# A transformer decoder stack on eight cores: fillers and 32-row strips on TensorE, a shorter weight chain, mixtures in two banks, and a new order

## The chip, the cores and the metric

One Trainium2 chip, all 8 cores. Each core handles 2 of the 16 sequences; nothing is exchanged. The time is that of the slowest core, in microseconds of device time for one execution. Engines: TensorE (PE; its weight loads are PEld), VectorE (DVE), ScalarE (ACT), GpSimd (POOL), SyncE (SP, which here only issues DMAs). Each works through its own queue in order.

## The reference

`x` and `ctx` are 16 x 128 tokens x 128 features. Four layers, each with self attention, cross attention and a feed-forward part, most with a pre-norm:

```
L0  rope attention, 16 heads of 8, causal | retention-like product | butterfly MLP:
      h = gelu(butterfly_up(x @ W_exp + b_exp) + up_bias); x += butterfly_down(h) @ W_con + ...
L1  Fourier filter with a fractal dimension taken from sequence 0 + an error-correcting code
    | masked cross attention | top-2 of 8 linear experts
L2  relative-position attention: softmax((q+u) k^T + skew((q+v) rel^T)) | relu cross attention
    | attention and a top-2 mixture of 8 linear experts from one norm
L3  geodesic attention: weights exp(-3.2 ln(...angle of cosine)) | single-head attention
    | top-2 of 8 MLP experts, 128 -> 512 -> 128
```

A butterfly is nine sparse stages on 512 features. Seven act inside blocks of 128, two across blocks; both butterflies are applied to the weights, not to the tokens.

## The kernel before

Two own sequences are lanes 0 and 1. Lane 2, the head lane, holds the first 8 tokens of sequence 0 and runs only layer 0: its result gives the fractal dimension, a chain of small operations (`fractal`), and from that the filter matrix `circ`, which both other lanes need to begin layer 1.

Every stage of a lane is a generator that issues instructions for one engine and yields. `interleave` walks a string of `ORDER` for each engine; each digit lets one generator take a step (0, 1, 2 are the lanes; for TensorE 3 is `up_stages`, 4 `down_stages`, 5 the position table, 6 `fractal`, 7 `lift_weights`, 8 `bias_stages`). So the strings set the order on each engine, and semaphores hold an instruction until its data is there.

PSUM: each lane has a bank `own`; the four banks of `core` are shared by both lanes' scores, and `Holder.take` makes TensorE wait until the last reader has taken a bank; `aside` is one more.

- Up chain: the 512 columns of `W_exp` pass seven stages, each four products on TensorE into `aside` and one copy on ScalarE (`up_copies`), then two stages across blocks on VectorE (`up_cross`), then four transposes. `bias_stages` and `up_bias_cross` send one bias column through the same stages a second time.
- Down chain: GpSimd does the cross stages of `W_con` (`down_cross`), then seven rounds of four products and a copy on VectorE (`down_copies`).
- Attention (`attention`): heads are 8 features, so the keys are spread: `spread_keys` multiplies the keys by a mask `head_of` into `kX`, 4 groups of 4 heads, 512 columns each. `scores` is a product of all 128 rows per group. VectorE takes the row maximum and subtracts it (`shift_scores`, two operations per group), TensorE transposes, ScalarE takes the exponential (`exponentials`), TensorE multiplies by the values (`values_of`, on 32-column strips), transposes back, VectorE divides.
- Relative attention: eight position products go to DRAM (`write`) and are read back skewed (`read`), in two planes; VectorE adds them to the scores (`relative_scores`).
- Linear mixtures: `linear_experts` writes four experts into `own`, VectorE adds them to x one by one, then the other four, then the gates' product for the biases.
- MLP mixture: `mlp_hidden` for four experts, `mlp_out` for the four, twice.

Of the kernel before, what the change touches and what calls it, by code (L numbers as in the profile page):

```python
# [35 lines left out]
LATER_PIECES = 3  # L43
STAGES_OF = {0: 1, INNER_STAGES: 1, 1: 2, INNER_STAGES + 1: 2, 3: 4, INNER_STAGES + 3: 4}
# [16 lines left out]
        "12031111304003230101041022511111000001010101011001110111000001111010000101100",  # L61
    "sync":
        "12110100010",
    "tensor":
        "210130111111310123001111100000130001200804201804183420343222122222228284823282401452021211706007"
        "677161701170171070710101111010110111110100101000010010010010101011011010111101000000000111111110"
        "111111000001011010010110010111111001000101001000000011100101110101111010010000010001100110010011"
        "110000011111011011010010101000100010101001010101010101010",
    "vector":
        "201121200111110011112229910000200090119028022511183011582201101252092051202044804822458022288282"  # L70
        "588822252666661271176177077077767677777777017707011111110100000011101111100010100010111111111101"
        "011111000101110001110000010000000000011001100001111111111110001101101010000001111111100000011111"
        "001000100011000001011000111110101110010110101010101100110100011100001000011011101011011110101000"
        "001101100000001011110011111000000111100011011101001011110000000100111011000001011000011110000101"
        "0",
    "scalar":
        "103121131130100000310333222222231012210151040455415010055551510101111100010010010111101101100000"
        "001111111001100000111110010001101000001110111000001110110001101100010111011100101000101001010010"
        "1010101010",
# [3 lines left out]
class Seen:  # L83


    def __init__(self):
        self.count = {}
# [6 lines left out]
def interleave(order, programs):  # L94

    for lane in order:
        next(programs[int(lane, 16)])
    for program in programs:
        for _ in program:
            pass  # L100

# [13 lines left out]
def decoder_program(nc, dram, cols, out):  # L115

    with ExitStack() as whole:
# [23 lines left out]
        bias_psum, bias_taken = sem("bias_psum"), sem("bias_taken")  # L141
# [21 lines left out]
        slots_ready = lane_sems("slots_ready")  # L163
# [12 lines left out]
        up_psum, up_taken, down_psum, down_taken, cross_done = (  # L176
# [1988 lines left out]
```

## Time and profile before

| | |
|---|---|
| time, median of 3 runs | 337.22 us (335.95 to 337.49) |
| profiled execution, its own time | 330.82 us |
| its span on the slowest core | 329.0 us (others 322.6 to 328.7) |
| TensorE busy | 256.0 us (78%), weight loads 171.9 |
| VectorE / ScalarE / GpSimd busy | 188.5 / 115.2 / 70.5 us |
| granted TensorE clock, mean per core | 0.833 to 0.862 |

Busy is the time in which an engine had an instruction under way; overlapping matmuls count once. The granted clock is a share: 1.00 is 2.4 GHz, 0.50 is 1.2 GHz, and a value between them for a stretch means that both occurred.

### The profile page before, as it was taken

Reading aid. Unit: us, or ns where it says so; the run is one execution under the profiler, and the core shown is the slowest. Engines: PE = TensorE matmul, PEld = TensorE weight load, DVE = VectorE, ACT = ScalarE, POOL = GpSimd, SP = SyncE. Lnnn points to the kernel's source line nnn. Section 1 sums busy time; section 2 is a strip of 40 time slices with the busy share of each in tenths; the row PEclk is TensorE's granted clock in tenths of the full one; section 3 lists DMA queues with packets and bytes.
Section 4 is the critical chain, followed back from the end, with each engine's and each line's share of the span. In section 5 each row is a group of like instructions: output and inputs, shape, how many; then the busy total and the mean of one; then the engine's idle time right before and its main releaser. Section 6 shows DMA issues by size and latency. Waiting matters only on the chain.

```text
span 329.0 us, 4201 instructions; the slowest of 8 cores (322.6 to 329.0 us)
## 1 busy us (share of the span) xinstructions
PE 256.0 (78%) x1540; PEld 171.9 (52%) x1540; DVE 188.5 (57%) x533; ACT 115.2 (35%) x246; POOL 70.5 (21%) x100
## 2 busy tenths in 40 slices
PE   0796999986899978987658897965844247789895
PEld 0664899884336634343334664532311225578894
DVE  2168777468738766535768678975785353321203
ACT  1120512144733322141222432321399962322230
POOL 4658021006500010172424015300000000100000
PEclk9999898589599995899597999995677555559999
DMA  6999920000000000078620000000000000000000
GB/s 157 305 345 334 337 89 2 0 0 3 1 0 0 2 0 2 6 187 207 182 58 2 0 2 0 2 1 1 0 0 0 2 0 0 0 2 0 1 2 16
DMA packets 11318, 18.50 MB, mean 56 GB/s; under 512 B 561, under 2 KB 9793, under 8 KB 10657
## 3 DMA queue, kind: packets, MB, share of 16 engines
q1 hardware_dynamic: 11298, 18.23, 18.7%
q8 instruction: 12, 0.20, 0.2%
q14 instruction: 8, 0.07, 0.1%
HBM read 14.96 MB, written 3.28 MB: 55 GB/s over the span
## 4 chain that ended last, share of the span: by engine, by line
PE 53%; DVE 19%; ACT 11%; DMA 6%; issue 6%; SPq 3%; POOL 2%; POOLq 0%; DVEq 0%
PE core L1681 5%; PE core L419 5%; PE own L575 5%; PE own L585 4%; PE own L445 4%; PE core L428 3%; PE core L409 3%; PE core L1755 3%; DVE x_all L942 3%; DMA stages<-in_stages 3%; DVE pT L833 3%; PE own L567 2%; DVE hs L832 2%; PE aside L1681 2%; DMA sx<-shift 2%
## 5 line engine op out<-in xcount | busy, mean ns | idle before, releaser
L1438 POOL TENSOR_TENSOR rs<-mv,minus_half 128x1 f32<-128x1 f32 (+1 forms) x27 | 16.1, 598 | 185.2 <-DVE mv L769 185.2
L1445 POOL TENSOR_TENSOR kX<-qk,first 128x512 f32<-128x512 f32 x40 | 41.8, 1071 | 21.9 <-ACT qk L1173 17.9
L419 PE MATMUL core<-kX,qk 128*128 128x512 f32 (+1 forms) x88 | 43.4, 592 | 0.5 <-ACT qk L1180 0.4
L942 DVE SCALAR_TENSOR_TENSOR x_all<-own,gate,x_all 128x128 f32<-128x128 f32 x48 | 16.8, 349 | 34.3 <-PE own L585 26.3
L1202 ACT ACTIVATE sx<-core 128x512 f32<-128x512 f32 (+1 forms) x44 | 23.6, 563 | 29.4 <-PE core L428 28.9
L428 PE MATMUL core<-first,pT 128*128 128x128 f32 x160 | 25.6, 295 | 8.8 <-DVE pT L854 5.2
L428 PEld LDWEIGHTS core<-first,pT 128*128 128x128 f32 x160 | 19.8, 151 | 18.5 <-DVE pT L854 7.3
L832 DVE TENSOR_REDUCE hs<-core 128x4 f32<-128x512 f32 (+1 forms) x36 | 22.5, 624 | 9.5 <-PE core L419 9.5
L445 PE MATMUL own<-sx,v 128*32 128x128 f32 (+1 forms) x416 | 19.9, 304 | 8.8 <-DVE v L1016 8.8
L833 DVE TENSOR_TENSOR pT<-core,hs 128x512 f32<-128x512 f32 (+1 forms) x36 | 22.6, 628 | 0.7
L1161 ACT COPY xnT<-own 128x128 f32<-128x128 f32 (+1 forms) x24 | 6.2, 259 | 45.9 <-PE own L355 45.9
L445 PEld LDWEIGHTS own<-sx,v 128*32 128x32 f32 (+1 forms) x416 | 14.2, 122 | 14.8 <-DVE v L1016 10.2
L575 PE MATMUL own<-xnT,later 128*128 128x128 f32 x128 | 20.4, 329 | 1.0 <-DVE x_all L942 0.8
L355 PE MATMUL own<-first,xn 128*128 128x128 f32 (+1 forms) x24 | 8.7, 374 | 15.7 <-DMA first<-in_first 8.5
L419 PEld LDWEIGHTS core<-kX,qk 128*128 128x128 f32 (+1 forms) x88 | 15.6, 194 | 9.6 <-issue 7.6
L575 PEld LDWEIGHTS own<-xnT,later 128*128 128x128 f32 x128 | 19.5, 240 | 1.3 <-DVE x_all L942 1.0
L355 PEld LDWEIGHTS own<-first,xn 128*128 128x128 f32 (+1 forms) x24 | 3.9, 167 | 25.7 <-DVE xn L775 8.8
L409 PE MATMUL core<-stages,qvT 128*128 128x512 f32 x32 | 15.4, 622 | 0.8 <-issue 0.8
L585 PE MATMUL own<-later,pT 128*128 128x128 f32 x128 | 15.0, 276 | 0.8 <-ACT pT L1240 0.8
L1240 ACT ACTIVATE pT<-own 128x512 f32<-128x512 f32 x16 | 9.6, 599 | 16.5 <-PE own L575 16.5
L585 PEld LDWEIGHTS own<-later,pT 128*128 128x128 f32 x128 | 14.5, 191 | 1.0 <-issue 0.9
L775 DVE TENSOR_SCALAR xn<-x_all,mv,rs 128x128 f32<-128x128 f32 (+2 forms) x27 | 11.3, 418 | 6.3 <-POOL rs L1438 6.0
(274 smaller groups left out, 462.3 us busy)
## 6 DMA issues: line engine op xcount, KB each, us to landing
later<-in_later SPq DMA_DIRECT2D x1, 2404.5 KB, 21.8
later<-in_later SPq DMA_DIRECT2D x1, 2244.0 KB, 28.0
stages<-in_stages SPq DMA_DIRECT2D x2, 1024.0 KB, 13.5
later<-in_later SPq DMA_DIRECT2D x1, 2048.0 KB, 33.4
sx<-shift SPq DMA_DIRECT2D x8, 256.0 KB, 5.5
shift<-sx SPq DMA_DIRECT2D x4, 384.0 KB, 4.8
shift<-pT SPq DMA_DIRECT2D x4, 384.0 KB, 5.0
stages<-in_stages SPq DMA_DIRECT2D x2, 512.0 KB, 9.7
```

The lines of the kernel that those rows point to most:

```text
L409: nc.tensor.matmul(bank(b), qvT[u][:, later:later + SEQ], head_positions(g, later), start=True, stop=True)\
L419: nc.tensor.matmul(by_head(out, PER_GROUP), qk[u][:, 0:n], masked_keys(u, g), start=mask is None, stop=True)\
L428: last = nc.tensor.transpose(out, rows, ident)
L445: last = nc.tensor.matmul(own[u][rows:rows + 32, t * 128:t * 128 + n], v32[u][0:n, pair, 2 * b:2 * b + 2, :], sx[u][0:n, h * 128:h * 128 + ...
L575: last = nc.tensor.matmul(plane(own[u], c), field("L3_ffn_W1")[:, a:a + 128], xnT[u][:, :], start=True, stop=True)
L585: last = nc.tensor.matmul(plane(own[u], i), plane(pT[u], i * 4 + c), field("L3_ffn_W2")[:, a:a + 128], start=(c == 0), stop=(c == 3))
L832: yield from self.after(nc.vector.tensor_reduce(m, s, AX, ALU.max))
L833: nc.vector.tensor_tensor(group_heads(summed[u], g, n), s, per_head(m, n), ALU.subtract)\
L942: return nc.vector.scalar_tensor_tensor(out=self.x[u], in0=y, scalar=gate[u][:, e:e + 1], in1=self.x[u], op0=ALU.mult, op1=ALU.add)
L1202: nc.scalar.activation(group_heads(sx[u], g, n), group_heads(core, g, n), ACT.Exp, scale=HSCALE)\
L1445: nc.gpsimd.tensor_tensor(masked_keys(u, g), qk[u][:, None, 128:256].to_broadcast([128, PER_GROUP, SEQ]), rows_of_heads(g, SEQ), ALU.mult) ...
L1681: last = nc.tensor.matmul(out[:, at], plane(stage_matrices(i), c), source[:, at], start=True, stop=True)
```

## The change

1. Fillers: `warm_up` and `keep_warm` put products of a bf16 tile of ones, 128 x 512, into `aside` (no one reads them): 30 before the first work and 225 behind the up chain, at places of TensorE's string (digits 8 and 9).
2. Strips: the mask is now `quarter_of` (4 columns), `kX` is 512 columns for all 16 heads, made by one operation. `scores` and `cosines` use rows 32g to 32g+32 only; the position products too.
3. Up chain: `b_exp` rides as a 129th column; every stage is two halves in two banks (`aside`, bank 2) with two copies. The separate bias chain is gone.
4. Relative attention: the skewed part is put into the bank first, as a product with the identity (`skewed_scores`); VectorE's addition is gone. Each plane's read waits for its own write.
5. Mixtures: the two halves of experts go to `own` and to a bank of `core`, the gates' transpose and bias product to the bank `own2`. The MLP's hidden products alternate between two banks, its outputs between two banks, one expert at a time.
6. ScalarE's table loads are issued ahead of the wait of their stage; the geodesic column sums go by four groups instead of two halves.
7. All strings of `ORDER` are new.

```diff
     "tensor":
-        "210130111111310123001111100000130001200804201804183420343222122222228284823282401452021211706007"
+        "888888888888888888888888888828222012282222022223320000022000202020103233200032004303403304330334"
...
+WIDTH = DIM + 1
+HALVES = 2
+FILLER, LATE_FILLER = "8", "9"
...
+        def pair_bank(u, i):
+            return core[:, (2 * u + i) * 512:(2 * u + i) * 512 + 512]
...
+                rows = group_rows(g)
+                nc.tensor.matmul(bank(b), qvT[u][rows, later:later + SEQ], positions_of(later)[rows], start=True, stop=True)\
...
+            def skewed_scores(self, u, g):
+                if g == 0:
+                    self.pe.wait_ge(bd_back[u], 32)
+                if g == GROUPS // 2:
+                    self.pe.wait_ge(bd_back_late[u], 32)
+                self.take_bank(g, probs_ready[u], g + 1)
+                nc.tensor.matmul(bank(g), ident, dshift[u][:, g * 512:g * 512 + 512], start=True, stop=False)
+
+            def scores(self, u, g, first=True, n=SEQ):
+                if g == 0:
+                    self.wait(expanded[u])
+                if first:
+                    self.take_bank(g, probs_ready[u], g + 1)
+                rows = group_rows(g)
+                nc.tensor.matmul(by_head(bank(g)[0:n, 0:PER_GROUP * n], PER_GROUP), qk[u][rows, 0:n], masked_keys(u)[rows],
+                                 start=first, stop=True).then_inc(scores_psum[u], 1)
...
             def spread_keys(self, u):
                 self.wait(k_ready[u])
-                for g in range(GROUPS):
-                    nc.gpsimd.tensor_tensor(masked_keys(u, g), qk[u][:, None, 128:256].to_broadcast([128, PER_GROUP, SEQ]),
-                                            rows_of_heads(g, SEQ), ALU.mult).then_inc(expanded[u], 1)
-                    yield
+                nc.gpsimd.tensor_tensor(masked_keys(u), qk[u][:, None, 128:256].to_broadcast([128, PER_GROUP, SEQ]),
+                                        rows_of_quarters(SEQ), ALU.mult).then_inc(expanded[u], 1)
...
                 def read(u, p):
-                    if p == 0:
-                        sp.wait_ge(bd_out[u], 32)
-                        sp.wait_ge(bd_out_late[u], 32)
+                    sp.wait_ge((bd_out, bd_out_late)[p][u], 32)
...
             def mlp_mixture(self, u):
                 yield self.norm_transpose(u)
                 yield self.router(u, "L3_ffn_W_router")
-                for part in range(2):
-                    for e in range(part * FOUR, part * FOUR + FOUR):
-                        yield self.mlp_hidden(u, e)
-                    yield self.mlp_out(u, part)
+                for e in range(2):
+                    yield self.mlp_hidden(u, e)
                 yield self.gate_transpose(u)
                 yield self.gate_bias(u, "L3_ffn_b2")
+                for e in range(EXPERTS):
+                    if e + 2 < EXPERTS:
+                        yield self.mlp_hidden(u, e + 2)
+                    yield self.mlp_out(u, e)
...
-                        chunk_products(aside, s, w_up if s > 0 else wide_in).then_inc(up_psum, 1)
-                        yield
+                        for half in range(HALVES):
+                            if s > 0:
+                                pe.wait_ge(up_taken[half], s)
+                            if half == 1:
+                                t.holder.take(2, up_taken[half], s + 1)
+                            chunk_products(half_bank(half), s, w_up if s > 0 else up_in, (2 * half, 2 * half + 1), WIDTH)\
+                                .then_inc(up_psum[half], 1)
+                            yield
...
-                def bias_stages():
...
+                def keep_warm(n):
+
+                    pe.wait_ge(up_copied, 1)
+                    for _ in range(n):
+                        nc.tensor.matmul(aside[:, :], warm[:, 0:128], warm[:, :], start=True, stop=True)
                         yield
```

Where instructions move. TensorE in the setup, around the later stages of the two weight chains; before (`own2` is the head lane, `w_up` with `aside` the up chain, `w_down` the down chain, `up_column` the bias chain):

```order
L445 MATMUL own2<-sx2,v322 32x8 x16
L1681 MATMUL core<-up_column,stages 128x1 x4
L470 MATMUL own2<-first,sx2 8x128 x2
L1681 MATMUL core<-up_column,stages 128x1 x4
L1681 MATMUL core<-w_down,stages 128x128 x4
L1681 MATMUL core<-up_column,stages 128x1 x4
L487 MATMUL own2<-first,att2 128x8
L1696 MATMUL aside<-first,w_up 128x128 x4
L491 MATMUL own2<-first,attT2 8x128
L1681 MATMUL core<-up_column,stages 128x1 x4
L500 MATMUL own2<-ctx_sq2,first 8x128
L1681 MATMUL core<-w_down,stages 128x128 x4
```

and now:

```order
L557 MATMUL own2<-ctx_sq2,first 8x128
L497 MATMUL own0<-sx0,v320 32x128 x8
L1738 MATMUL core<-wide_in,stages 128x128 x4
L1738 MATMUL aside<-w_up,stages 128x129 x2
L520 MATMUL own0<-first,sx0 128x128 x2
L1738 MATMUL core<-w_up,stages 128x129 x2
L1738 MATMUL core<-w_down,stages 128x128 x4
L544 MATMUL own0<-first,att0 128x128
L1738 MATMUL aside<-w_up,stages 128x129 x2
L1738 MATMUL core<-w_up,stages 128x129 x2
L548 MATMUL own0<-first,attT0 128x128
```

Before, the head lane's attention (`L470`, `L487`, `L491`) stands among the last stages of all three chains. Now it is over (only its retention product `L557` is left) when the down chain's first stage comes, and the two chains alternate.

TensorE in the relative attention; before (`L409` are position products, `L419` scores):

```order
L355 MATMUL own0<-first,xn0 128x128
L409 MATMUL core<-stages,qvT1 128x512
L395 MATMUL own2<-xnT0,later 128x128
L397 MATMUL own0<-xnT0,later 128x128
L380 MATMUL own0<-later,xnT0 128x128
L409 MATMUL core<-stages,qvT0 128x512 x8
L419 MATMUL core<-kX1,qk1 128x512 x4
L385 MATMUL aside<-ctxT1,later 128x128
L380 MATMUL aside<-later,ctxT1 128x128
```

and now (`L444` position products, `L460` the skewed part, `L469` scores, `L1773` fillers):

```order
L1773 MATMUL aside<-warm 128x512
L429 MATMUL own2<-xnT1,later 128x128
L431 MATMUL own1<-xnT1,later 128x128
L412 MATMUL own1<-later,xnT1 128x128
L1773 MATMUL aside<-warm 128x512 x3
L444 MATMUL core<-rel,qvT1 128x512 x6
L460 MATMUL core<-sx0,first 128x512
L444 MATMUL core<-rel,qvT1 128x512
L1773 MATMUL aside<-warm 128x512 x3
L460 MATMUL core<-sx0,first 128x512
L444 MATMUL core<-rel,qvT1 128x512
L460 MATMUL core<-sx0,first 128x512 x2
L469 MATMUL core<-kX0,qk0 128x512 x4
```

The first lane's skewed part now stands among the second lane's position products, with fillers ahead of it.

TensorE near the end; before (`L575` hidden products, `L585` output products of the MLP):

```order
L575 MATMUL own1<-xnT1,later 128x128 x4
L575 MATMUL own0<-xnT0,later 128x128 x4
L575 MATMUL own1<-xnT1,later 128x128 x4
L575 MATMUL own0<-xnT0,later 128x128 x4
L585 MATMUL own1<-later,pT1 128x128 x16
L575 MATMUL own0<-xnT0,later 128x128 x4
L585 MATMUL own0<-later,pT0 128x128 x16
L575 MATMUL own1<-xnT1,later 128x128 x4
L575 MATMUL own0<-xnT0,later 128x128 x4
```

and now (`L640` hidden, `L652` output, `L497` the second lane's geodesic values):

```order
L1773 MATMUL aside<-warm 128x512 x12
L497 MATMUL own1<-sx1,v321 32x128 x4
L1773 MATMUL aside<-warm 128x512 x3
L614 MATMUL own2<-first,gate0 8x128
L497 MATMUL own1<-sx1,v321 32x128 x4
L620 MATMUL own2<-later,qk0 128x128
L640 MATMUL own0<-xnT0,later 128x128 x4
L497 MATMUL own1<-sx1,v321 32x128 x4
L652 MATMUL core<-later,pT0 128x128 x4
L497 MATMUL own1<-sx1,v321 32x128 x4
L640 MATMUL own2<-xnT0,later 128x128 x4
```

Before, both lanes go through their MLPs together. Now lane 0's MLP stands around lane 1's geodesic values, behind fillers, and lane 1's MLP is last.

## Rows read from the trace of the kernel before

**Rows 1.** Busy time by stretch: start:end length, PE, PEld, DVE, ACT, POOL, clock, DMA share, GB/s.

```profile
0.00:89.60 89.60, 72.09 (x507) 56.40 (x507) 56.39 (x175) 26.67 (x67) 35.90 (x60) 0.87 0.45 144
89.60:220.30 130.70, 110.98 (x631) 61.46 (x632) 87.02 (x215) 39.81 (x99) 31.36 (x34) 0.92 0.17 41
220.30:329.00 108.70, 72.88 (x403) 54.00 (x401) 45.13 (x145) 48.76 (x81) 3.25 (x6) 0.70 0.01 2
```

**Rows 2.** The same view of finer stretches, columns as in rows 1.

```profile
49.00:66.00 17.00, 17.00 (x153) 14.98 (x152) 10.33 (x37) 3.10 (x11) 2.31 (x3) 0.68 0.00 1
...
157.00:185.00 28.00, 21.41 (x134) 13.01 (x135) 21.61 (x35) 6.87 (x17) 8.36 (x8) 0.82 0.25 62
...
220.30:256.00 35.70, 19.94 (x33) 7.72 (x31) 23.78 (x59) 21.42 (x30) 1.09 (x2) 0.67 0.00 0
256.00:290.00 34.00, 20.10 (x122) 14.84 (x122) 13.44 (x54) 17.39 (x33) 2.16 (x4) 0.50 0.00 0
...
300.00:327.00 27.00, 23.46 (x199) 22.38 (x197) 6.86 (x24) 5.89 (x11) 0.00 (x0) 1.00 0.00 1
```

**Rows 3.** Groups of instructions: busy us, mean ns; idle us before them, releaser.

```profile
L419 PE MATMUL core<-kX,qk 128*128 128x512 f32 (+1 forms) x88 | 43.4, 592 | 0.5 <-ACT qk L1180 0.4
L1445 POOL TENSOR_TENSOR kX<-qk,first 128x512 f32<-128x512 f32 x40 | 41.8, 1071 | 21.9 <-ACT qk L1173 17.9 <-DVE qk L799 3.9
...
L445 PE MATMUL own<-sx,v 128*32 128x128 f32 (+1 forms) x416 | 19.9, 304 | 8.8 <-DVE v L1016 8.8
...
L1681 PE MATMUL core<-up_column,stages 128*128 128x1 f32 x48 | 8.4, 296 | 0.0
```

**Rows 4.** Timeline of the setup: start us, length us, engine, line, operation.

```profile
10.34 1.04 POOL L1490 TENSOR_TENSOR down_mine<-wide_in,first 128x512 f32<-128x512 f32 x1 [3.96 <-DMA wide_in<-in_wide]
...
67.73 0.16 DVE L1809 TENSOR_TENSOR up_bias<-up_column,first 128x4 f32<-128x4 f32 x1
...
69.65 0.69 DVE L1815 COPY w_down<-core 128x512 f32<-128x512 f32 x1 [1.04 <-PE core L1681]
...
75.27 0.28 DVE L880 TENSOR_TENSOR x_all<-x_all,own 8x128 f32<-8x128 f32 x1 [0.74 <-PE own L363]
...
89.32 0.29 DVE L1889 COPY circ<-core 128x128 f32<-128x128 f32 x1 [0.79 <-PE core L1746]
```

**Rows 5.** Timeline of one lane's planes in the relative stage.

```profile
149.21 1.25 SPq L1642 DMA_DIRECT2D shift<-sx  x2
...
153.68 1.25 SPq L1642 DMA_DIRECT2D shift<-pT  x2
...
159.79 2.58 SPq L1654 DMA_DIRECT2D sx<-shift  x4
...
166.53 0.69 DVE L852 TENSOR_TENSOR pT<-core,sx 128x512 f32<-128x512 f32 x1 [3.97 <-DMA sx<-shift]
```

**Rows 6.** Timeline of a bf16 product of 512 columns and the next.

```profile
100.28 0.38 PE L418 MATMUL core<-maskadd_bf,ident_bf 128*128 128x512 bf16 x1
...
100.50 1.02 PE L419 MATMUL core<-kX,qk 128*128 128x512 f32 x2
```

**Rows 7.** Timeline of the geodesic and single-head stages.

```profile
237.38 1.15 ACT L1273 ACTIVATE pT<-sx,first 128x1024 f32<-128x1024 f32 x1 [0.76 <-DVE sx L994]
...
266.12 1.99 ACT L1299 ACTIVATE sx<-sx 128x1024 f32<-128x1024 f32 x2
...
279.40 0.29 DVE L768 BATCH_NORM_STATS2 stats<-x_all 128x6 f32<-128x128 f32 x1
...
288.12 0.29 DVE L768 BATCH_NORM_STATS2 stats<-x_all 128x6 f32<-128x128 f32 x1
```

**Rows 8.** Timeline of the MLPs and the store.

```profile
291.40 7.65 PE L575 MATMUL own<-xnT,later 128*128 128x128 f32 x40 [0.26 <-DVE gate L913]
...
316.43 7.38 PE L585 MATMUL own<-later,pT 128*128 128x128 f32 x64
...
326.59 0.84 SPq L1660 DMA_DIRECT2D out<-x_all  x2
```

More of the change, by code:

```diff
@@ L472, in values_transpose, with attention @@
                 last.then_inc(o_psum[u], 1)
-            def attention(self, u, mask=None, n=SEQ, after_scores=None):
+            def attention(self, u, mask=None, n=SEQ, after_scores=None, skewed=False):
                 for g in range(GROUPS):
-                    yield self.scores(u, g, mask, n)
+                    if mask is not None:
+                        yield self.mask_scores(u, g, mask, n)
+                    if skewed:
+                        yield self.skewed_scores(u, g)
+                for g in range(GROUPS):
+                    yield self.scores(u, g, mask is None and not skewed, n)
                 if after_scores is not None:
@@ new lines, in mlp_out @@
+            def mlp_out(self, u, e):
+                if e == 0:
+                    self.pe.wait_ge(later_in[2], 16)
+                self.pe.wait_ge(expert_relu[u], e + 1)
+                last_one = e == EXPERTS - 1
+                self.holder.take(2 * u + e % 2, x_done[u] if last_one else expert_added[u], 2 if last_one else e + 1)
+                for c in range(4):
+                    a = (e * 4 + c) * 128
+                    last = nc.tensor.matmul(pair_bank(u, e % 2)[:, 0:128], plane(hidden_of(u, e), e % FOUR * 4 + c),
+                                            field("L3_ffn_W2")[:, a:a + 128], start=(c == 0), stop=(c == 3))
+                last.then_inc(expert_psum[u], 1)
@@ L953, in add_linear_experts, with add_gate_bias, add_hidden_expert @@
                 self.wait(y_taken[u])
[L955 removed]
+            def add_gate_bias(self, u):
                 self.wait(y_psum[u])
[L957 to L961 removed]
+                nc.vector.tensor_tensor(self.x[u], self.x[u], keys_bank[:, 128:256], ALU.add).then_inc(bias_added[u], 1)
                 yield
[L963 removed]
+                self.wait(bias_added[u])
+            def add_hidden_expert(self, u, e):
+                self.dve.wait_ge(expert_psum[u], e + 1)
+                return self.add_expert(u, pair_bank(u, e % 2)[:, 0:128], e)
             def unit_rows(self, u):
@@ L1092, in relative_attention @@
                     yield self.take_positions(u, g)
-                for g in range(GROUPS):
-                    yield from self.relative_scores(u, g)
+                self.dve.wait_ge(bd_out_late[u], 32)
+                yield from self.attention(u)
                 yield from self.normalise(u)
```

448 lines of the change are left out of this document (224 added, 224 removed).

## Prediction

> **What bounds the kernel now.** I read first the busy time of each engine in three parts of the span [rows 1]: up to the filter matrix `circ` (89.6 us), from there to the end of the first lane's second mixture (220.3 us), and the rest. TensorE is busy 72.1 + 111.0 + 72.9 = 256 of 329 us, VectorE 56 + 87 + 45 = 188, the others far less. No engine is full, so the span is a chain through all of them, but in the middle TensorE fills 85% of the time. Its granted clock is 0.87, 0.92 and 0.70, so much of that busy time is work at the lower of its two levels. The finer stretches [rows 2] say where: 49 to 66 us (0.68), 157 to 185 (0.82), and nearly everything from 220 to 290 us (0.67, then 0.50). The engine had been waiting much there; where it is dense (300 to 327 us, 23.5 of 27 busy) the grant is 1.00.
>
> A grant g is a mix of 0.5 and 1, so the low share is 2(1-g). For TensorE's work that makes 17.0x0.64 + 21.4x0.36 + 19.9x0.66 + 20.1x1.00 = 10.9 + 7.7 + 13.1 + 20.1 = 52 us at the low level [rows 2]. At the high level it would take about half: 26 us of busy time, some of it off the path.
>
> Then the chain. In the setup the head lane's x is complete at 75.5 us, and the fractal chain to `circ` takes 14.1 us more [rows 4]. In the last part one ScalarE run serves both lanes' geodesic stages, from 237.4 to 268.1 us [rows 7]; the two MLPs come after it, together, as nothing but TensorE work.
>
> **Setup, 0 to 89.6 us.** Removed: the separate bias chain. Its 48 one-column matmuls are 8.4 us of TensorE [rows 3], and it finishes `up_bias` at 67.9, before which no GELU can run [rows 4]. The weight chain of the down side ends at 70.3. What bounds the new order is that down chain: its crossing on GpSimd can start when `wide` has landed, 10.3 us [rows 4]. The crossing is two 1.04 us products and some five further operations, about 7 us, and in the new order only one key spread (1.07 us, [rows 3]), three rstd and small ones stand before its end: about 24 us. Seven rounds follow, each one TensorE step of four matmuls and one 0.69 us copy [rows 4]; with the gaps I take 2.2 us, 15.4 in all, and 5 us for the attention work between them: 45. The head's GELU and product are then ready but for the last product, 5 us more: head x at 50 instead of 75.5, the fractal chain unchanged, `circ` at 64.6. Gain 25. VectorE allows it: of its 56 us here I count some 36 ahead of the head's x in the new order. The two-halves form of the up chain only has to stay ahead of the down chain, as do the wider copies: cost nothing under that cover; without it some 7 x 0.5 us.
>
> **Middle, 89.6 to 220.3 us.** (a) In the relative stage one lane's two writes are issued at 149.2 and 153.7, and its first read waits for both until 159.8; the first add starts at 166.5 [rows 5]. The first write has landed by then for some 5 us. With the new waits only the second write's issue (to 154.9) stands ahead of that read in SP's queue: 4.9 us earlier. Gain 4.5. (b) The skewed scores are added on TensorE: 8 adds of 0.69 us leave VectorE (5.5 us), half on the path: gain 2.7. TensorE gets 8 products like a score: 0.86 us each where two matmuls are chained, 7 us, hidden in the DMA wait; cost 0, or 3.4 if not hidden. (c) Mixtures in two banks: the second product and the gates' product no longer stand between the adds, about 1 us each way, twice per lane: gain 4. (d) Scores on strips of 32 rows. A score of 512 columns costs 0.99 us a pair of matmuls (43.4 us for 44, [rows 3]). Strips help only when several stand next to each other in the queue. Of 48 scores and cosines, 22 stand alone, 12 in pairs, 14 in threes or fours. No row has such strips; the nearest is L445, where column strips do overlap (416 matmuls of mean 304 ns in 19.9 us, [rows 3]). Bounds: nothing saved, or all of a group but its first (18 + 5 position products). I take half on TensorE and 2.5 us on the path. The 32 operations of key spreading that go save GpSimd 30 us and the path nothing: L1445 is waited for, but GpSimd is idle most of the time. (e) Clock: at 0.92 the low work is 0.16 x 111 = 17.8 us [rows 1]; half of it comes back, half of that on the path: gain 4. (f) Fillers: 76 stand here. A filler is a bf16 product of 512 columns: start to start 0.22 us at the high level, as the mask's product is from the product behind it [rows 6], and twice that at the low one, so 16.5 us are put in the queue. TensorE waits 20 us here now, so most fall into waits; cost 2.2. Sum -15.5: 115.2.
>
> On (d) the Trainium skill, TensorE: Matmul & The Clock Gate, Measured speedup vs the span model, has four strips of K=32 run 3.07 times as fast as one after the other. By it the 14 grouped scores alone would save about 8 us of TensorE and the 12 in pairs at most 5, close to my half; so the sum would be about the same.
>
> **End, 220.3 to 329 us**, as a chain, since the lanes now lie apart: the first lane runs its MLP while the second is in its geodesic stage. First lane to ScalarE's start: 17.1 us today [rows 1, 7], much of it at the low level, I take 11; ScalarE 30.7/2 = 15.4; the second lane's norm, projection and cosines begin only about then (its gate copy stands behind that ScalarE run): 11 and 3 of waiting; ScalarE 15.4; values to x 5.5 (11.3 today from 268.1, with the other lane between); single-head attention 7 (8.7 today, at the low level); norm and gates 3.5 (3.3 today) [rows 7, 8]; its own MLP: 8 experts of two products of four, each 0.92 us (7.38/8, [rows 8]), 14.7; last add and store 3 (2.4 from the store's issue, [rows 8]). Sum 89.5, with 2.5 for collisions 92.0. Gain 16.7.
>
> **Sum.** 64.6 + 115.2 + 92.0 = 271.8 us of span, with 1.8 outside it as now (330.82 - 329.0) 273.6. The profiled execution stands 1.9% under the median of the runs (337.22); I keep that ratio: 278.9, **279 us**.
>
> A check from TensorE's side: 256 us busy, less 26 (clock), 9 (bias), 17 (strips), plus 7 (skew), plus 255 fillers, 30 of them partly at the low level, at 0.22 = 57: 268 us in 271.8. The engine would be almost full; that leaves no room below, and it is the reason for the range upwards.
>
> **Rivals.** (1) *Strips do not overlap*: TensorE keeps 17 us, about 9 on the path: 288. For it: no such row. Against: L445's overlap. (2) *Fillers displace work*: they stand at fixed places, and if the chip's waits lie elsewhere, each displaces 0.22 us of whatever is behind it on TensorE, and VectorE waits for that. A third of them displacing is 255 x 0.22 / 3 = 19: 298. For it: 98% full by the check. (3) *The low level stays in the last part*, as TensorE still waits for ScalarE there: its 149 fillers cost up to 0.21 more each (31 us, a third of it on the path) and the 11 us of halved work come back: 300. Against: those waits are what the fillers fill. (4) *Slower*: a denser TensorE on all eight cores is granted less. The place is the whole run; at a grant r the 268 us take 268/r, and above the old span for r below 0.81; at 0.81 it gives 331 of span, 339. Against it: 1.00 in the dense stretch [rows 2].
>
> On (4) the Trainium skill, TensorE: Matmul & The Clock Gate, Seeing it yourself, says that dense matmuls on three or more cores of a die are held at 13/16 of full clock, but not with operands that are all ones, as the fillers' are. By that rule the time would be near 339; the trace of before does not show it, 27 dense us at 1.00.
>
> **How the numbers follow.** Forecast 0.62 (its own range 266 to 290), strips 0.10, displaced work 0.14, low level 0.05, slower 0.03, better than forecast (to 258, where TensorE's gaps and a shorter setup come together) 0.06. A change within 0.5% is about what the measurement cannot tell from none: 0.01, if (2) and (3) come together. Range: 260 to 304 leaves out the tails of (3), (4) and the best case. Faster 0.96, same 0.01, slower 0.03.
>
> **What would show it.** `circ` copied at 60 to 68 us and head x some 14 before it; reads of a plane some 5 us after its own write; grant above 0.95 in the last part; strip scores whose start-to-start is under 0.5 us where four stand together; second lane's MLP alone at the end, about 15 us of TensorE; fillers busy about 50 to 55 us and TensorE above 90% busy. I am wrong if the setup stays above 75 us (VectorE bound there, +10), or if VectorE's idle time before shifts and adds grows behind rows of fillers.

## The result, and the profile after

The changed kernel takes **308.22 us** (median of 10 runs, 307.0 to 312.97), the one before, beside it, 335.38 (329.82 to 339.42). The ratio is **0.928, 95% interval 0.923 to 0.934**: 7.2% faster, where 279 us with a range of 260 to 304 was forecast. The sign was right, the size was not: less than half of the forecast gain came. A program on all eight cores has a second, slower state in some of its executions, and the ratios count only those without it, so they differ from the quotient of the medians (0.919 here).

The profiled execution took 310.25 us, its span 308.2. The cores do not agree; this is the list of cores of the kernel after, with the span and the mean granted clock of each.

```profile
core 0: 300.7 us, clock 0.955
core 1: 304.8 us, clock 0.938
core 2: 301.0 us, clock 0.955
core 3: 301.6 us, clock 0.955
core 4: 308.2 us, clock 0.928
core 5: 295.7 us, clock 0.971
core 6: 300.1 us, clock 0.955
core 7: 301.5 us, clock 0.949
```

The longer span always goes with the lower clock. Over all cores of all its runs (104 pairs, grants 0.918 to 0.982) the span is a straight line in the grant, 2.8 us for each 0.01, with a scatter of 0.5 us: 301.6 us at 0.95, and, prolonged a little, 287.6 at 1.00. So I can compare kernels in two numbers, the grant that they get and the span at equal grant, which is far finer than medians. The kernel's time is that of its slowest core, on average 6 us above its mean core.

The same three parts as [rows 1], core 4: up to `circ`, to the end of the first lane's second mixture, and the rest (length, busy us of PE, PEld, DVE, ACT, POOL, clock, DMA share, GB/s).

```profile
0.00:71.60 71.60, 67.24 (x464) 43.77 (x464) 43.91 (x144) 26.95 (x68) 21.75 (x50) 0.90 0.56 180
71.60:200.40 128.80, 120.71 (x675) 59.73 (x675) 71.63 (x189) 39.83 (x97) 12.14 (x17) 0.92 0.18 42
200.40:308.20 107.80, 101.62 (x616) 61.70 (x616) 51.60 (x175) 53.02 (x94) 4.67 (x7) 0.95 0.01 2
```

And of core 5, the least disturbed one, cut at its own events.

```profile
0.00:65.00 65.00, 60.31 (x464) 39.83 (x464) 43.90 (x143) 26.74 (x68) 21.68 (x50) 1.00 0.62 199
65.00:189.20 124.20, 116.21 (x676) 57.74 (x675) 71.55 (x188) 39.90 (x98) 12.28 (x18) 0.96 0.19 43
189.20:295.70 106.50, 100.24 (x617) 61.03 (x616) 51.82 (x175) 52.94 (x94) 4.67 (x7) 0.97 0.01 2
```

Forecast were 64.6, 115.2 and 92.0. On core 5 the setup is 65.0, within half a microsecond of the forecast; core 4 lost 6 us in it at a grant of 0.90. The middle (before 130.7) gained 2 to 6 us where 15.5 was forecast, and the end (108.7) 1 to 2 where 16.7 was. TensorE is now busy 94% of the span. The groups that answer to [rows 3], with the late fillers (L1773) first (busy us, mean ns, idle us before):

```profile
L1773 PE MATMUL aside<-warm 128*128 128x512 bf16 x225 | 63.0, 404 | 0.0
L904 DVE TENSOR_REDUCE hs<-core 128x4 f32<-128x512 f32 (+1 forms) x44 | 28.0, 637 | 20.7 <-PE core L469 20.6
...
L469 PE MATMUL core<-kX,qk 32*128 32x512 f32 (+1 forms) x88 | 31.2, 644 | 0.6 <-ACT qk L1242 0.3
...
L444 PE MATMUL core<-rel,qvT 32*128 32x512 f32 x32 | 11.0, 631 | 0.2
```

The scores went from 43.4 to 31.2 us, the position products to 11.0. VectorE waits 20.7 us for scores. The timeline of the setup, answering to [rows 4]: the last copy of the down chain, the head's x, `circ`.

```profile
45.80 0.69 DVE L1872 COPY w_down<-core 128x512 f32<-128x512 f32 x1 [0.77 <-PE core L1738]
...
58.29 0.28 DVE L938 TENSOR_TENSOR x_all<-x_all,own 8x128 f32<-8x128 f32 x1 [2.69 <-PE own L395]
...
71.33 0.29 DVE L1942 COPY circ<-core 128x128 f32<-128x128 f32 x1 [0.48 <-PE core L1809]
```

The last part, answering to [rows 7, 8]: the end of ScalarE's run for the second lane, that lane's x, its norm at last transposed, its MLP and the store.

```profile
262.70 2.17 ACT L1364 ACTIVATE sx<-sx 128x512 f32<-128x512 f32 x4
264.78 0.28 ACT L1296 ACTIVATE gate<-gate 128x8 f32<-128x8 f32 x1
264.97 1.05 ACT L1303 ACTIVATE pT<-own 128x512 f32<-128x512 f32 x2
...
276.07 0.29 DVE L934 TENSOR_TENSOR x_all<-x_all,own 128x128 f32<-128x128 f32 x1 [0.86 <-PE own L395]
...
277.58 0.35 DVE L850 TENSOR_SCALAR xn<-x_all,mv,rs 128x128 f32<-128x128 f32 x1
...
280.96 0.28 PE L387 MATMUL own<-first,xn 128*128 128x128 f32 x1
...
289.17 2.05 PE L640 MATMUL own<-xnT,later 128*128 128x128 f32 x16 [0.26 <-DVE gate L971]
```

L1296 and L1303 are the first lane's: its gates and its ReLUs stand on ScalarE behind the second lane's run, so that all but the first two hidden products of its MLP lie behind 264.9 us, between the second lane's steps. On all eight cores 43.3 to 43.4 us pass from the end of ScalarE's run to the end of the span; the forecast's terms for it (5.5 + 7 + 3.5 + 14.7 + 3) make 33.7.

### The profile page after: what moved, and what is told of

Read it like the earlier page. It is cut to its first block, busy times and chain, and to the rows that moved or that the text cites. A ratio compares the mean times of both kernels' runs of the same rounds, so it can differ in the third digit from the quotient of the medians.

```text
span 308.2 us, 4583 instructions; the slowest of 8 cores (295.7 to 308.2 us)
## 1 busy us (share of the span) xinstructions
PE 289.6 (94%) x1755; PEld 165.2 (54%) x1755; DVE 167.1 (54%) x504; ACT 119.8 (39%) x259; POOL 38.6 (13%) x74
## 3 DMA queue, kind: packets, MB, share of 16 engines
q1 hardware_dynamic: 11298, 18.23, 20.7%
## 4 chain that ended last, share of the span: by engine, by line
PE 73%; DVE 14%; issue 6%; ACT 5%; POOL 2%; POOLq 0%; DVEq 0%; ACTq 0%
PE core L469 9%; PE aside L1773 9%; PE core L478 7%; PE own L497 5%; PE own L640 4%; PE core L652 4%; PE core L444 3%; PE core L1738 3%; PE aside L1766 3%; PE core L489 3%; PE core L460 3%; DVE x_all L1002 2%; PE core L1818 2%; DVE hs L904 2%; PE own L387 1%
## 5 line engine op out<-in xcount | busy, mean ns | idle before, releaser
L1773 PE MATMUL aside<-warm 128*128 128x512 bf16 x225 | 63.0, 404 | 0.0
L904 DVE TENSOR_REDUCE hs<-core 128x4 f32<-128x512 f32 (+1 forms) x44 | 28.0, 637 | 20.7 <-PE core L469 20.6
L1773 PEld LDWEIGHTS aside<-warm 128*128 128x128 bf16 x225 | 22.3, 105 | 29.1 <-issue 14.5
L469 PE MATMUL core<-kX,qk 32*128 32x512 f32 (+1 forms) x88 | 31.2, 644 | 0.6 <-ACT qk L1242 0.3
L905 DVE TENSOR_TENSOR pT<-core,hs 128x512 f32<-128x512 f32 (+1 forms) x44 | 27.9, 639 | 0.9
L497 PE MATMUL own<-sx,v 128*32 128x128 f32 (+1 forms) x416 | 22.4, 281 | 0.0
L497 PEld LDWEIGHTS own<-sx,v 128*32 128x32 f32 (+1 forms) x416 | 14.7, 113 | 10.0 <-issue 6.6
L1002 DVE SCALAR_TENSOR_TENSOR x_all<-core,gate,x_all 128x128 f32<-128x128 f32 x32 | 11.1, 349 | 12.2 <-PE core L652 11.8
L640 PE MATMUL own<-xnT,later 128*128 128x128 f32 x128 | 17.1, 279 | 0.5 <-DVE gate L971 0.5
L850 DVE TENSOR_SCALAR xn<-x_all,mv,rs 128x128 f32<-128x128 f32 (+2 forms) x27 | 10.0, 373 | 11.6 <-POOL rs L1498 11.3
L640 PEld LDWEIGHTS own<-xnT,later 128*128 128x128 f32 x128 | 15.4, 192 | 1.1 <-DVE gate L971 0.7
L1504 POOL TENSOR_TENSOR kX<-qk,first 128x512 f32<-128x512 f32 x10 | 10.7, 1070 | 40.9 <-ACT qk L1235 33.0
L111 ACT ACT_TABLE_LOAD x11 | 14.1, 1283 | 0.9 <-PEq L2208 0.7
L469 PEld LDWEIGHTS core<-kX,qk 32*128 32x128 f32 (+1 forms) x88 | 8.0, 182 | 8.9 <-issue 7.0
L444 PE MATMUL core<-rel,qvT 32*128 32x512 f32 x32 | 11.0, 631 | 0.2
L1269 ACT COPY sx<-own 128x256 f32<-128x256 f32 (+1 forms) x13 | 4.6, 357 | 16.3 <-PE own L497 16.3
L1766 PE MATMUL aside<-warm 128*128 128x512 bf16 x30 | 9.7, 488 | 1.3 <-POOL warm L1580 1.3
```

What stands on the lines that cost most here:

```text
L444: nc.tensor.matmul(bank(b), qvT[u][rows, later:later + SEQ], positions_of(later)[rows], start=True, stop=True)\
L469: nc.tensor.matmul(by_head(bank(g)[0:n, 0:PER_GROUP * n], PER_GROUP), qk[u][rows, 0:n], masked_keys(u)[rows], start=first, stop=True).then ...
L497: last = nc.tensor.matmul(own[u][rows:rows + 32, t * 128:t * 128 + n], v32[u][0:n, pair, 2 * b:2 * b + 2, :], sx[u][0:n, h * 128:h * 128 + ...
L640: last = nc.tensor.matmul(plane(out, c), field("L3_ffn_W1")[:, a:a + 128], xnT[u][:, :], start=True, stop=True)
L904: yield from self.after(nc.vector.tensor_reduce(m, s, AX, ALU.max))
L905: nc.vector.tensor_tensor(group_heads(summed[u], g, n), s, per_head(m, n), ALU.subtract)\
```

## The experiments

All are the changed kernel with one edit, except where said. Medians of one group of runs move by 1 to 4 us with the chip and its grants (the changed kernel itself came out at 308.2 and, in x17, at 312.7, outside the 307 to 309 expected there), so for small effects I read the span at grant 0.95 on each kernel's own line; the changed kernel's is 301.6 us, with a mean grant of 0.950. For kernels whose grants stay far below 0.95 (x1, x2, x3, x8, x10, x11) such a value would be a prolongation, so there I compare times.

**The late fillers, all, the first 77, the last 148 (x1, x2, x3).**

```diff
-ORDER["tensor"] with 225 digits 9
+x1: none; x2: without the first 77; x3: without the last 148
```

> The 225 late fillers are taken out of TensorE's order, everything else stays. They are 63 us of TensorE's busy time. Theory A (they displace real work where the queue is dense, and pay in the last part): the middle gets shorter by up to 10 us, the last part longer by more, since its 62 us of real products fall back to the low level as they did before the change (grant 0.95 to about 0.75); the whole some 5 to 20 us slower than the changed kernel. Theory B (they pay nothing, TensorE's clock is granted as it is): 10 to 25 us faster, grants unchanged. Theory C (they pay everywhere): over 25 us slower.

> Only the first 77 late fillers are taken out (one in the setup, 76 between circ and the end of the first lane's second mixture). TensorE was busy there 120.7 of 128.8 us, 23.0 of it fillers. Theory A (displacement): some half of the 23 us comes back, 8 to 12 us faster, the grant of the stretch stays above 0.88. Theory B (they hold the clock): the grant of 71.6 to 200 us falls from 0.92 to about 0.85 and the time stays within 3 us or gets longer.

> Only the last 148 late fillers are taken out (after the first lane's second mixture). They are 39.6 of TensorE's 101.6 busy us there. Theory A: the grant there falls from 0.95 to 0.75 or less, 62 us of real products take some 20 us more, 10 us or so of displaced work come back: 5 to 15 us slower. Theory B (the clock does not depend on them): grant stays near 0.95 and the kernel gets 5 to 12 us faster.

x1 took 343.6 us, 3.2% *slower than the kernel before* (ratio 1.032, 1.027 to 1.037), its grants 0.74 to 0.77 in the profiled execution. x2 took 330.6 (0.994, 0.990 to 0.997), x3 318.5. Theory C held for x1, B for x2 and A for x3: the fillers are worth 35 us, those of the middle 22, those of the end 10. That is more than the whole gain of 27 us: without them the rest of the change loses to the kernel before. The windows of x1's slowest core (columns as above) show how.

```profile
100.00:230.00 130.00, 107.74 (x486) 53.69 (x485) 65.21 (x171) 29.96 (x74) 11.09 (x15) 0.70 0.18 41
230.00:342.00 112.00, 84.19 (x453) 58.12 (x452) 46.84 (x159) 51.65 (x90) 3.19 (x5) 0.68 0.01 2
```

Over its whole span that core's TensorE is busy 284.7 us; less some 10 of early fillers, that is 275 us for products that take 217 in the changed kernel (289.6 less 72.7 of fillers). The fillers make the work that is there a fifth cheaper, more than they add. They are not free at equal clock either, which x13 and x14 price below.

**Shorter fillers (x8, x11).**

```diff
-nc.tensor.matmul(aside[:, :], warm[:, 0:128], warm[:, :], start=True, stop=True)
+x8:  nc.tensor.matmul(aside[:, 0:128], warm[:, 0:128], warm[:, 0:128], start=True, stop=True)
+x11: nc.tensor.matmul(aside[:, 0:256], warm[:, 0:128], warm[:, 0:256], start=True, stop=True)
```

> All 225 late fillers have 128 columns instead of 512. Theory A (what counts is that TensorE is busy for long enough, fillers must have length): the grant falls to 0.80 to 0.88 and the kernel is 5 to 25 us slower. Theory B (any product in the queue holds the clock, and length only displaces): 5 to 15 us faster, with grants at 0.95.

> All 225 late fillers have 256 columns. No fillers gave 343.6, 128 columns 336.6, 512 columns 308.2. Theory A (what holds the clock is TensorE's share of busy time, in proportion): 322 to 330. Theory B (it is a step; half as long is enough in most waits and displaces less): 300 to 312.

x8: 336.6 us (ratio 1.003, 0.984 to 1.021), mean grant 0.82. x11: 314.9 (0.942, 0.931 to 0.953), mean grant 0.90. None, 128, 256 and 512 columns give 343.6, 336.6, 314.9 and 308.2: neither proportional nor a step at 128, and 314.9 lies between the two theories of x11. The mean grants are 0.76, 0.82, 0.90 and 0.95 in the same order; half-length fillers buy most of the gain, 29 of 35 us.

**Early fillers (x12).** The digits 8 are taken out.

> The 30 fillers at the start (1.3 to 10.2 us and two later) are taken out. Theory A (they raise the clock before the first real product at 10.2 us): the setup's circ comes 2 to 6 us later. Theory B (they only delay the first product, by about 1 us): circ 1 us earlier and the kernel within 1.5 us.

317.0 us (0.945, 0.930 to 0.961); 307.4 at grant 0.95, 6 us worse. `circ` comes at 70.4 to 75.0 us on the eight cores, mean 72.4, where it came at 64.9 to 71.3, mean 68.3. Theory A: without them the first projection takes 1.87 or 1.88 us on all eight cores, as in the timeline of x12's core 5; in the changed kernel the same row has 1.06 on all eight.

```profile
9.34 1.88 PE L401 MATMUL own<-xnT,first 128*128 128x8 f32 x8 [0.32 <-ACT xnT L1223]
```

**Strips (x4), and strips without fillers (x10).** Scores and cosines all read strip 0, so the output is not the reference's.

```diff
-                rows = group_rows(g)
+                rows = group_rows(0)
```

> All scores and cosines read the first strip of 32 rows (a wrong result: each group then has the first group's heads), so that neighbours in the queue cannot overlap; nothing else changes. Theory A (the forecast's size: strips save TensorE 17 us, a part of it on the path): 5 to 12 us slower than the changed kernel, and groups of four scores take about 3.6 us where they take 1.14 now. Theory B (strips do not matter, as most scores stand alone or VectorE follows anyway): within 2 us.

> Both at once: all scores on the first strip of 32 rows (wrong result) and no late fillers. With fillers the loss of the overlap cost 15 us. Theory A (the strips shorten TensorE's work, but without fillers the shorter work only makes TensorE sparser, and the clock gives the saving back): within 5 us of the kernel without late fillers (343.6), at a higher grant. Theory B (strips and fillers add up): about 15 us slower than it, 355 to 362.

x4: 323.2 us (0.972, 0.969 to 0.976), 15 us slower than the changed kernel, more than the 5 to 12 of theory A. At grant 0.95 it stands at 309.1, 7.5 us above, and its mean grant is 0.924 against 0.950, worth the rest. The four scores that stand together, in x4 (core 7) and in the changed kernel (core 4):

```profile
147.80 3.69 PE L469 MATMUL core<-kX,qk 32*128 32x512 f32 x8
```

```profile
142.36 1.14 PE L469 MATMUL core<-kX,qk 32*128 32x512 f32 x8
```

Four products in 1.14 us instead of 3.69, a factor of 3.2. The Trainium skill, TensorE: Matmul & The Clock Gate, Measured speedup vs the span model, has 3.07 times as fast for four strips of K=32; by that, the trace agrees. Over the whole kernel the scores keep TensorE busy for 47.3 us in x4 and 31.2 in the changed kernel. x10 took 359.1 us (1.060, 1.046 to 1.074), 15.5 above x1 by the medians and some 9 by the ratios (1.060 against 1.032): nearer to Theory B, the strips' gain comes with fillers and without. My idea that the clock takes it back was wrong.

**The skewed products (x5).** Left out, with their part of the relative scores.

```diff
-                nc.tensor.matmul(bank(g), ident, dshift[u][:, g * 512:g * 512 + 512], start=True, stop=False)
```

> The eight products that add the skewed scores on TensorE (L460, 8.1 us of its time) are left out (a wrong result: the relative scores lack their skewed part); all waits stay. The prediction took them as hidden in the wait for the DMA (cost 0, or 3.4). Theory A (they stand on the path): 5 to 8 us faster than the changed kernel. Theory B (hidden): within 1.5 us.

307.8 us (0.919, 0.906 to 0.933), by the median no difference: Theory B, it seems. But at grant 0.95 it stands at 294.9, 6.7 us below, and its mean grant is 0.931. So the eight products are on the path with 6.7 of their 8.1 us, and the lower grant takes 5 us back. Neither theory had both halves. Where it is lower shows in core 0 of both kernels, first the changed kernel, then x5 (columns as above):

```profile
126.50:133.30 6.80, 6.80 (x9) 1.78 (x9) 0.69 (x1) 0.32 (x1) 0.00 (x0) 0.50 0.48 116
133.30:140.20 6.90, 5.93 (x25) 2.41 (x25) 3.17 (x5) 0.66 (x2) 1.60 (x2) 0.99 0.45 107
```

```profile
126.50:133.30 6.80, 5.82 (x11) 1.56 (x15) 1.38 (x2) 0.26 (x1) 0.00 (x0) 0.50 0.47 116
133.30:140.20 6.90, 6.52 (x26) 3.43 (x19) 5.22 (x8) 1.47 (x3) 2.04 (x2) 0.51 0.82 193
```

The low stretch in the relative stage is twice as long in x5. That it is so because TensorE has less to do there is likely, but not shown.

**The read waits (x15).**

```diff
-                    sp.wait_ge((bd_out, bd_out_late)[p][u], 32)
+                    sp.wait_ge(bd_out[u], 32)
+                    sp.wait_ge(bd_out_late[u], 32)
```

> A plane's read from DRAM waits again until both planes of its lane have been written, as before the change (term (a), taken as a gain of 4.5 us). Theory A (the read is on the path): the first adding product L460 of each lane comes 3 to 4 us later and the kernel is 2 to 5 us slower. Theory B (position products and fillers cover it): within 1.5 us.

309.0 us; 303.7 at grant 0.95, 2.1 above. On six cores of the changed kernel the first L460 stands 59.5 us behind `circ`, and in x15 it stands 59.5 to 60.1 behind it on seven of eight. The reads moved, the product hardly did. SP's queue and TensorE, first the changed kernel (core 5, `circ` at 64.99), then x15 (core 2, `circ` at 64.57):

```profile
114.90 3.59 SPq L1713 DMA_DIRECT2D sx<-shift  x2
...
120.83 3.38 PE L444 MATMUL core<-rel,qvT 32*128 32x512 f32 x12
...
124.49 1.10 PE L460 MATMUL core<-sx,first 128*128 128x512 f32 x2 [0.28 <-ACT pT L1258]
```

```profile
118.81 1.27 SPq L1714 DMA_DIRECT2D sx<-shift  x2
...
120.43 3.38 PE L444 MATMUL core<-rel,qvT 32*128 32x512 f32 x12
...
124.08 1.72 PE L460 MATMUL core<-sx,first 128*128 128x512 f32 x2 [0.28 <-ACT pT L1258]
```

The read starts 49.9 us behind `circ` in the one and 54.2 in the other. In both, L460 starts 3.7 us behind the start of six of the other lane's position products (x12, as an fp32 product has two rows in the trace): they stand ahead of it in TensorE's queue, and the read lands behind their cover. But only just: on three cores of x15 L460 waits 0.4 to 0.9 us for the DMA and comes up to 0.6 us later. The first plane's earlier read gains no more than that there; the rest of the 2.1 us over the whole kernel I did not trace to a place.

**More and fewer fillers (x6, x13, x14).** x6 puts four fillers into each of the two waits of 0.9 us ahead of the relative stage's transpositions, x13 doubles the 46 of the relative stages, x14 takes one from each row of three or more.

> Eight late fillers more: four in each lane's relative stage ahead of the first transposition of scores, where TensorE stands idle 0.9 us (for VectorE's L905). All eight cores fall to the low level some 15 us behind that place. Theory A (the low stretch behind it comes from that hole): the stretch at the low level between 145 and 165 us goes on most cores, 3 to 6 us faster. Theory B (it comes from elsewhere): within 1.5 us, grants as before.

> The 46 late fillers of the two relative stages (some 113 to 165 us) are doubled. Behind this stage all eight cores fall to the low level for some 8 us. Theory A (the stage is still too sparse for the clock): the low stretch at 145 to 165 us goes, and with it 4 us, against which up to 10 us of fillers stand in the queue: within 3 us either way, with a grant near 0.97. Theory B (the queue is full there and each filler displaces real work): 6 to 10 us slower, grants as before.

> One filler is taken from each row of three or more (27 of 225, 6 us of TensorE's time at the high level). Theory A (rows are a little too long and displace real work by a part of a filler each): 2 to 5 us faster at the same grant. Theory B (the fillers pay for themselves also at the margin: 76 of them in the middle were worth 22 us, 0.29 each): 2 to 8 us slower, with a lower grant.

x6: 310.3 us, at grant 0.95 301.9: nothing, Theory B. The stretch that x6 and x13 aim at, at the low level somewhere between 145 and 165 us, is there on six of the eight cores in the profiled execution of the changed kernel (not on all, as was expected there), on five in x6 and on none in x13, where seven fall at about 111 to 113 us instead. x13: 313.0 (0.948, 0.941 to 0.954), at grant 0.95 309.3, 7.7 above, with the mean grant up from 0.950 to 0.964. Both theories are half right: 46 more fillers displaced 7.7 us of work, 0.17 each, and earned 4 us of clock. x14: 308.8, at grant 0.95 300.3, 1.3 below, grant 0.947: 27 fillers less are neither gain nor loss, and at equal grant each took only 0.05 us of path. Near this number of fillers, displacement and clock cancel.

**The end part (x7, x9).** x7 gives the first lane's ReLUs and transposed norm to VectorE and pulls its hidden products ahead, with 31 fillers less. x9 reorders: the second lane's values first, the first lane's products in the holes of its chain. Its string also has 10 fillers less (215 for 225), which its expectation does not say, so order and fillers are not told apart in it.

```diff
 x9, TensorE's string from the second lane's first values on:
-"1999010010101000101000099110191019..."
+"1111100000101000011010100101099999..."
```

> The first lane's MLP no longer waits for ScalarE: its ReLUs and its transposed norm are copied by VectorE, its eight hidden products stand ahead of or among the second lane's values, its eight output products behind them, and 31 fillers that stood there are gone. Theory A (the last 43.3 us, from the end of the second lane's ScalarE run to the end of the span, are long because the first lane's MLP lies in them, behind ScalarE): these 43.3 us become 36 to 40, and the kernel 3 to 7 us faster than the changed one. Theory B (the second lane's own chain sets them): within 2 us.

> Only the order of the last 43 us is changed: on TensorE the second lane's four groups of values and their transposition stand ahead of all that is left of the first lane's MLP, whose products are then spread over the holes of the second lane's chain (while its x is added and normed, its scores taken, its gates made); VectorE's adds and ScalarE's ReLUs of the first lane move back in the same way. Theory A (from the end of the second lane's ScalarE run to its single-head keys 15.5 us pass where 5.5 were forecast, because the first lane's products stand ahead in TensorE's queue): those 15.5 become 8 to 11 and the kernel 3 to 7 us faster than the changed one. Theory B (the first lane's 14 us of products have to be done anyway and only move): within 2 us.

x7: 314.1 us (0.943, 0.927 to 0.958), at grant 0.95 301.3. x9: 312.3, at grant 0.95 300.9. Both Theory B within its 2 us. x9 shows what the second lane's own chain is. Its values on core 0, whose ScalarE run ended at 253.0:

```profile
254.60 0.63 PE L497 MATMUL own<-sx,v 128*32 128x128 f32 x8 [1.17 <-DVE v L1075]
255.71 0.63 PE L497 MATMUL own<-sx,v 128*32 128x128 f32 x8 [0.47 <-DVE v L1075]
256.81 0.63 PE L497 MATMUL own<-sx,v 128*32 128x128 f32 x8 [0.47 <-DVE v L1075]
257.91 0.44 PE L520 MATMUL own<-first,sx 128*128 128x128 f32 x2 [0.47 <-ACT sx L1269]
...
262.00 0.27 PE L544 MATMUL own<-first,att 128*128 128x128 f32 x1
...
267.58 0.28 PE L387 MATMUL own<-first,xn 128*128 128x128 f32 x1
```

Each group of values now waits for VectorE's column sums, 1.1 us a group, and the attention is normalised at 259.4. From there the first lane's products are ahead again: L544 comes 2.6 us later than it could, L387 1.5 later than its input (266.1). Without them x would stand about 8 us behind ScalarE's run (an estimate: 10.8 less the 2.6). The reorder saved 2 us in the values and lost most of it behind the same products.

**Both small gains together (x16), and the changed kernel again beside it (x17).** x16 has x9's order and x14's shorter rows, together 36 fillers less.

> The new order of the last 43 us (x9) and one filler less in each row of three or more (x14) together; whole computation. Over all cores of their runs each lay about 1 us under the changed kernel at the same grant. Theory A (the two gains add and the grant stays at 0.945): 1 to 3 us faster than the changed kernel of the same call. Theory B (every microsecond of TensorE's work that goes is given back by the grant): within 1 us.

> The changed kernel itself, unchanged, on the same chip and beside the same runs of the kernel before, so that x16 can be compared with it: 307 to 309 us at grants of 0.92 to 0.98.

x16: 311.7 us (ratio to before 0.931, 0.925 to 0.937); x17: 312.7 (0.941, 0.938 to 0.944). At grant 0.95: 299.9 against 301.7. It is the only version that was measured beside the changed kernel, and stands below it by 1% in the ratios (whose intervals do not touch) and 0.3% in the medians: 1.8 us less work, of which the grant (0.938 against 0.945) takes 2 back on the mean core. But the changed kernel's own ratio is 0.928 in one group of runs and 0.941 in the other, a larger step than this one, so I would not claim more than a tie.

Fillers in the kernel before, alone, were not tried: all eight of its PSUM banks are in use there (`aside` too, by L385 in the relative attention). So how much of the gain fillers alone would have brought stays open, and so does what the new order and the mixtures bring.

## Why the prediction was wrong, step by step

- **Setup, 64.6 us: near at full clock, and not on the slowest core.** Cores 5 and 6 have `circ` at 65.0 and 64.9. That is partly luck: on core 5 the down chain ends at 44.3 us (45 taken), the head's x comes at 52.2 (50 taken), the fractal chain takes 13.1 (14.1 taken), and the prediction's own terms, 50 and 14.1, make 64.1. On core 4 the down chain ends at 46.5 and the head's x comes at 58.6, with TensorE at a grant of 0.66 in between. The failed assumption is that the low level was over.
- **(a) the read waits, 4.5 us: missed.** The read comes as forecast right behind the second write (on core 4 at 125.84, behind 124.54 us), but six position products of the other lane cover nearly all of the difference (x15). Over the whole kernel it is worth 2.1 us at most. The step failed at "gain", not at "earlier".
- **(b) the skewed scores, gain 2.7 and cost 0: mis-sized.** The products are on the path with 6.7 us at equal grant (x5).
- **(c) the mixtures, 4 us:** not measured alone; open.
- **(d) strips, 2.5 us on the path: mis-sized the other way.** TensorE's saving is 16.6 us (43.4 to 31.2 and 15.4 to 11.0). The check and rival (1) took 17, but (d) itself only half of 18 + 5, so the prediction holds two sizes of one thing. For the scores and cosines alone 15 us arrive in the time (x4), 7.5 at equal grant and the rest through the clock. By which wait they arrive is not shown: VectorE waits 20.5 us for scores in x4 and 20.6 in the changed kernel.
- **(e), (f) the fillers: the largest misses, in both directions.** Together they are worth 35 us (x1), more than the 26 us of TensorE's time that the check took back through the clock. But they are not as good as free: one more costs 0.17 us where the queue is full (x13), one less gives back 0.05 in the longer rows (x14), so that the 76 of the middle cost between 4 and 13 us (an estimate) where 2.2 was taken. And they do not hold the clock everywhere: 0.92 on core 4 in the middle, as before the change (0.74 without them, x2), with low stretches on every core. Rival (2), one third displaced and 298 us, named this mechanism; in a full queue more than a third is displaced (0.17 of 0.22).
- **The end, 92.0 us against 107.8.** The waiting and the last MLP were near: the second lane's ScalarE run starts 11.9 us behind the first one's end on core 4 (14 taken), norm and gates take 3.0 (3.5), the MLP and the store 19.0 (17.7). Wrong were: first lane to ScalarE's start 16.6 (200.2 to 216.8) where 11 was taken; the second ScalarE run, 19.5 (245.3 to 264.9) where 15.4 was, the first lane's single-head steps and waits lying in it; "values to x 5.5", which is 11.5, some 8 of it the lane's own chain (the 11.3 of before was not doubled by the other lane, as I took it) and 3 the first lane's products; and 3.0 us more that L387 stands behind those products. The sentence that the first lane runs its MLP while the second is in its geodesic stage was false: ScalarE, which makes its gates and ReLUs, is taken by that very stage.
- **The slowest of eight.** 287.6 us at full clock is 16 over the forecast span of 271.8; the other 21 us are low stretches on the slowest core. I forecast one core with next to none. I also scaled by 1.019 because the profile before stood under its median; the profile after stands 0.7% over it, so that this added 5 us for no reason and hid part of the miss.
- **Rivals.** (1) fell: the strips overlap. (2) was right in mechanism. (3) fell in the end part as a whole, 0.95 to 0.97, and holds as single stretches. (4) fell: grants up to 0.98 on single cores. From 265 to 295 us, while all eight cores still work, TensorE is busy for 26.6 to 28.3 of the 30 us on each of them, at a grant of 1.00 on all. Core 4's last 43 us, of whose 39.0 busy us 5.0 are fillers:

```profile
265.00:308.20 43.20, 38.95 (x316) 33.00 (x310) 14.36 (x61) 12.68 (x30) 1.09 (x2) 1.00 0.02 4
```

By the rule of the Trainium skill, TensorE: Matmul & The Clock Gate, Seeing it yourself (13/16 of full clock once three cores of a die run dense matmuls, though not with all-ones operands, as the fillers' are), some 339 us was to be expected, an estimate; the rows say otherwise, and the measurement decides.

## What to carry to other kernels

On several cores the time is that of the core with the most low stretches: plot span against granted clock over all cores of all runs, and compare kernels at equal grant and by the grant that they get; an edit can take 7 us of work away and move the median by nothing. Price a filler by what it costs in a full queue and what it buys in clock, in the kernel that has it: here the changed kernel without its late fillers was slower than the kernel before. And before a stage is put under another one's wait, look which engine that other stage holds.

## What the runs showed of the hardware

- The low level came also without long waits. On core 5 TensorE fell to it at 152.4 us, when its longest waits in the 20 us before had been 0.92 and 0.85 us. More fillers in waits of this kind did not prevent it (x6, five cores of eight); with the stage's fillers doubled no core was low between 145 and 165 us (x13, mean grant 0.964). The fall on core 5:

```profile
132.00:152.30 20.30, 18.30 (x116) 9.28 (x108) 13.27 (x24) 5.61 (x13) 3.62 (x4) 1.00 0.40 88
152.30:162.50 10.20, 10.20 (x49) 5.10 (x49) 4.14 (x7) 1.57 (x3) 0.00 (x0) 0.50 0.00 1
```

- The same kernel gets different grants on different cores and runs, 0.918 to 0.982, and with them spans of 292 to 311 us, on one line with a scatter of 0.5 us.
- Taking full-height products away lowered the mean grant (x5, 0.950 to 0.931; TensorE busy 92 to 93% of the span), but so did making TensorE busier with scores that do not overlap (x4, 0.924; 94 to 95%, where the changed kernel has 93 to 94%). Why, stays open.
